# Attention steps re-ordered on TensorE: two bursts of max pieces, scores of four heads together, values and sums adjacent

## What was changed

Each step had four slots of pieces, of 1, 3, 4 and 4 twelfths; it now has two, of one half each. The scores of all four heads stand together, with the four mask matmuls of a diagonal step ahead of the four score matmuls, and wait for both exponentials of the step before, where each pair of heads waited for its own. The values and the sums follow each other with no piece between. VectorE's four quarter inversions in steps 5 and 6 stand behind both slots.

```diff
-SLOTS = (0, 1, 4, 8, 12)
+SLOTS = (0, 1, 2)
...
-                            if t in (5, 6) and slot in (1, 3):
+                            if t in (5, 6):
-                                invert(u, 0, (t - 5) * 2 + slot // 2)
+                                invert(u, 0, (t - 5) * 2 + slot)
...
-            def scores(u, t, hp):
+            def scores(u, t):
                 qb, kt = STEPS[t]
                 first = first_query(t)
-                if t == 0 and hp == 0:
+                diag = kt * P >= qb * QB
+                if t == 0:
                     pe.wait_ge(mrow_placed, u.at(16, 16))
-                if t == 0 and hp == 1 and exists(u.plus(2)):
-                    pe.wait_ge(qk_read, u.plus(2).at(2, 1))
-                if t > 0:
-                    pe.wait_ge(exp_done, u.at(2 * NS, 2 * t + hp - 1))
-                diag = kt * P >= qb * QB
+                    if exists(u.plus(2)):
+                        pe.wait_ge(qk_read, u.plus(2).at(2, 1))
+                else:
+                    pe.wait_ge(exp_done, u.at(2 * NS, 2 * t))
                 if diag:
-                    for i in range(2):
-                        nc.tensor.matmul(s_bank[hp][:, i, first:first + P], ident_b[:], hide_q[:], ...)
-                for h in (2 * hp, 2 * hp + 1):
-                    mm = nc.tensor.matmul(s_bank[hp][:, h % 2, first:QB], ...)
-                mm.then_inc(s_filled, 1)
+                    for h in range(GH):
+                        nc.tensor.matmul(s_bank[h // 2][:, h % 2, first:first + P], ident_b[:], hide_q[:], ...)
+                for h in range(GH):
+                    mm = nc.tensor.matmul(s_bank[h // 2][:, h % 2, first:QB], ...)
+                    if h % 2:
+                        mm.then_inc(s_filled, 1)
...
-                scores(u, 0, 0)
-                scores(u, 0, 1)
+                scores(u, 0)
                 for t in range(NS):
-                    if t + 1 < NS:
-                        scores(u, t + 1, 0)
                     pieces(u, t, 0)
                     if t + 1 < NS:
-                        scores(u, t + 1, 1)
+                        scores(u, t + 1)
                     pieces(u, t, 1)
                     weigh(u, t, pv_bank)
-                    pieces(u, t, 2)
                     weigh(u, t, den_bank)
-                    pieces(u, t, 3)
```

More of the change, by code:

```diff
@@ L1610, in pieces @@
                     piece(u.plus(1), c)
-            def scores(u, t, hp):
+            def scores(u, t):
                 qb, kt = STEPS[t]
                 first = first_query(t)
-                if t == 0 and hp == 0:
+                diag = kt * P >= qb * QB
+                if t == 0:
                     pe.wait_ge(mrow_placed, u.at(16, 16))
-                if t == 0 and hp == 1 and exists(u.plus(2)):
-                    pe.wait_ge(qk_read, u.plus(2).at(2, 1))
-                if t > 0:
-                    pe.wait_ge(exp_done, u.at(2 * NS, 2 * t + hp - 1))
-                diag = kt * P >= qb * QB
-                if diag:
-                    for i in range(2):
-                        nc.tensor.matmul(s_bank[hp][:, i, first:first + P], ident_b[:], hide_q[:], start=True, stop=False,
-                                         skip_group_check=True)
-                for h in (2 * hp, 2 * hp + 1):
-                    mm = nc.tensor.matmul(s_bank[hp][:, h % 2, first:QB], ks[0:3 * HD + 1, u.g % 2, h, kt * P:(kt + 1) * P],
+                    if exists(u.plus(2)):
+                        pe.wait_ge(qk_read, u.plus(2).at(2, 1))
+                else:
+                    pe.wait_ge(exp_done, u.at(2 * NS, 2 * t))
+                if diag:
+                    for h in range(GH):
+                        nc.tensor.matmul(s_bank[h // 2][:, h % 2, first:first + P], ident_b[:], hide_q[:], start=True,
+                                         stop=False, skip_group_check=True)
+                for h in range(GH):
+                    mm = nc.tensor.matmul(s_bank[h // 2][:, h % 2, first:QB], ks[0:3 * HD + 1, u.g % 2, h, kt * P:(kt + 1) * P],
                                           qs[0:3 * HD + 1, u.g % 2, h, qb * QB + first:(qb + 1) * QB],
                                           start=not diag, stop=True, skip_group_check=True)
-                mm.then_inc(s_filled, 1)
+                    if h % 2:
+                        mm.then_inc(s_filled, 1)
             def weigh(u, t, bank):
```

## The program it belongs to

```
x = x + 0.5 * ffn(layernorm(x))      # x: 8 x 1024 x 512 float32; ffn routes each token to 2 of 8 experts
x = x + attention(layernorm(x))
x = x + 0.5 * ffn(layernorm(x))

def attention(x):                    # 16 heads of 32, weights rounded to three values per group of 128
    q, k, v = split_heads(x @ wq.T), split_heads(x @ wk.T), split_heads(x @ wv.T)
    q, k = rope(q), rope(k)
    scores = where(causal, -inf, q @ k.T * 32 ** -0.5)
    y = softmax(scores) @ v
    return join_heads(y) @ wo.T
```

## Baseline

| what | value |
|---|---|
| time, median of 3 runs | 3862.99 us |
| time of the profiled execution, and its span | 3872.26 us, 3870.5 us |
| TensorE matmul busy | 3326.5 us (86%) |
| VectorE, ScalarE, GpSimd busy | 2192.8, 1346.2, 976.4 us |
| stretch 800 to 1600 us, in attention: TensorE busy, VectorE busy, ScalarE busy | 742.46, 460.97, 289.16 us |
| granted TensorE clock in that stretch | 0.94 of full speed |
| 1600 to 2400 us: TensorE busy, granted clock | 744.95 us, 0.94 |

### Its profile

One profiled execution on the slowest core, in us unless ns is written; L12 is line 12 of the kernel. 1 busy time (PEld: TensorE's weight loads), 2 busy tenths in 40 slices (PEclk: granted clock), 3 DMA queues, 4 the chain that ended last, 5 costly groups with the idle time before them and its releaser, 6 DMA issues. The chain is left out here.

```text
span 3870.5 us, 61412 instructions
## 1 busy us (share of the span) xinstructions
PE 3326.5 (86%) x20954; PEld 2187.7 (57%) x20954; DVE 2192.8 (57%) x4479; ACT 1346.2 (35%) x2396; POOL 976.4 (25%) x926
## 2 busy tenths in 40 slices
PE   5639996999999999899999999999998777739998
PEld 4438885645544545545545544544543455528887
DVE  6766665466466466465365466456445244466665
ACT  5503332143243343343242243243233333313333
POOL 4325552211111112111111111111110232214554
PEclk6669998789899999999898899899898888869999
DMA  8623332432422423433423422422422444313331
GB/s 285 234 28 99 107 101 89 133 114 87 139 83 86 140 83 101 124 87 101 120 88 87 133 83 87 138 83 86 118 72 56 158 154 152 119 12 97 106 104 47
DMA packets 196029, 417.98 MB, mean 108 GB/s; under 512 B 39750, under 2 KB 48966, under 8 KB 195680
## 3 DMA queue, kind: packets, MB, share of 16 engines
q1 hardware_dynamic: 166592, 346.36, 30.3%
q0 software_dynamic: 29120, 67.45, 5.5%
HBM read 267.79 MB, written 174.33 MB: 114 GB/s over the span
## 5 line engine op out<-in xcount | busy, mean ns | idle before, releaser
L1472 DVE TENSOR_REDUCE att_mxp<-banks 128x1 f32<-128x512 f32 (+3 forms) x1536 | 800.1, 550 | 777.0 <-PE banks L1593 770.7
L1368 ACT ACTIVATE att_probs<-banks 128x1024 f32<-128x1024 f32 (+3 forms) x768 | 585.1, 811 | 1019.0 <-PE banks L1630 1016.9
L1593 PE MATMUL banks<-att_ks,att_qs 96*128 96x512 f32 (+3 forms) x1536 | 599.0, 441 | 5.7 <-DVE att_mxp L1472 5.7
L1630 PE MATMUL banks<-att_qs,att_ks 97*128 97x512 f32 (+3 forms) x1536 | 446.0, 395 | 0.2 <-ACT att_probs L1368 0.2
L1591 PEld LDWEIGHTS banks<-att_hide_k,att_ident_b 128*128 128x128 bf16 x1024 | 102.1, 100 | 548.9 <-DVE att_mxp L1472 354.1
L1311 POOL TENSOR_TENSOR att_ra<-att_ra,att_roped_hi 128x512 fp32r<-128x512 f32 x128 | 160.6, 1275 | 989.0 <-ACT att_roped_hi L1353 989.0
L1650 PE MATMUL banks<-att_probs,att_v 128*32 128x512 f32 (+3 forms) x3072 | 361.7, 546 | 0.3 <-ACT att_acc L1376 0.3
L1593 PEld LDWEIGHTS banks<-att_ks,att_qs 96*128 96x128 f32 x1536 | 310.2, 213 | 90.9 <-DVE att_mxp L1472 61.0
L1650 PE MATMUL banks<-att_probs,att_ones 128*32 128x512 f32 (+3 forms) x3072 | 347.4, 527 | 0.0
L1591 PE MATMUL banks<-att_hide_k,att_ident_b 128*128 128x128 bf16 x1024 | 246.3, 241 | 91.9 <-DMA att_ks<-rope_tmp 75.2
L1630 PEld LDWEIGHTS banks<-att_qs,att_ks 97*128 97x128 f32 x1536 | 272.2, 207 | 26.8 <-ACT att_probs L1368 10.4
(11 more groups left out here) (224 smaller groups left out, 5749.2 us busy)
## 6 DMA issues: line engine op xcount, KB each, us to landing
att_qs<-rope_tmp SPq DMA_DIRECT2D x96, 512.0 KB, 6.9
att_ks<-rope_tmp SPq DMA_DIRECT2D x96, 512.0 KB, 12.8
ffn_route_x<-x SPq DMA_DIRECT2D x32, 1024.0 KB, 6.8
x_rows<-ffn_route_x SPq DMA_DIRECT2D x32, 1024.0 KB, 6.3
att_wqk<-weight_parts SPq DMA_DIRECT2D x32, 1024.0 KB, 13.6
rope_tmp<-att_roped_hi SPq DMA_DIRECT2D x64, 512.0 KB, 3.1
rope_tmp<-att_ra SPq DMA_DIRECT2D x64, 512.0 KB, 3.0
att_xt<-x SPq DMA_DIRECT2D x16, 1024.0 KB, 16.6
```

What stands on the lines that cost most here:

```text
L1368: nc.scalar.activation(probs[:, t % 2, 2 * hp:2 * hp + 2, first:QB], s_bank[hp][:, :, first:QB], ACT.Exp, scale=SCALE).then_inc(exp_done, 1)
L1472: nc.vector.tensor_reduce(mxp[:, h, c % len(PIECES):c % len(PIECES) + 1], w_bank[c % 2][:, 0:k1 - k0], AX.X, ALU.max).then_inc(mx_read, 1)
L1593: nc.tensor.matmul(bank[:, 0:k1 - k0], qs[0:3 * HD, u.g % 2, h, i * P:(i + 1) * P], ks[0:3 * HD, u.g % 2, h, k0:k1], start=not diag, stop= ...
L1630: mm = nc.tensor.matmul(s_bank[hp][:, h % 2, first:QB], ks[0:3 * HD + 1, u.g % 2, h, kt * P:(kt + 1) * P], qs[0:3 * HD + 1, u.g % 2, h, qb ...
```

## Expected

It took TensorE as the bound in attention. Costs of 6.2 us against 3.2 saved gave 3 us a unit, 95 us over 32 units, cut to 55 by granted clock: 3918 us, range 3835 to 3985.

## Timing with the edit

New time over old: 1.0323, so slower.

The changed kernel takes 3996.18 us, the median of 4 runs (3994.01 to 3997.11), against 3864.84 us for the kernel before in the same comparison: 131 us more, a ratio of 1.0323, 95% interval 1.0284 to 1.0362. Its profiled execution spans 3995.4 us.

The account below looks back on a forecast made before the run.

Parts of the forecast that it names:

- the clock: Whole kernel: TensorE idles more, so some of the 95 us comes back as granted clock, leaving 55 us.
- the savings: TensorE's boundaries between matmul groups in attention: about 3.2 us saved of each unit.
- The third piece waits: Bursts of three on two banks: third piece waits 0.4 us on average, 11 stalls, 4.5 to 5 us a unit.
- Adjacent values and sums: TensorE, values followed by sums with no piece between: about 0.15 us less a step.
- masks in front: TensorE, masks ahead of the scores in the eight diagonal steps: 0.1 us less in each.
- fewer piece groups: TensorE, pieces gathered into fewer groups: another 0.6 us saved a unit.
- Waiting for both exponentials: Scores at a unit's start, waiting for both exponentials: lose about 0.3 us.
- Two inversions in the gap: Two inversions in the short gap between the bursts of pieces: about 1 us more a unit.

Follow-up runs that it names:

- the other one of the same program: The kernel before with its slot table edited to (0, 0, 4, 8, 12), which gives each slot the same pieces: 3862.17 us, ratio 1.0013.

## Looking back

### Why the prediction had the direction right and the size wrong

The main cause of the loss is that three pieces of max scores now follow each other where only two banks take them. A unit has ten such bursts. In one of them two pieces go out together at 1320.20 us, and the third starts at 1321.50, after TensorE has stood idle for 0.56 us. Over 1600 us of attention TensorE waits 4.8 us a unit for these reductions, 0.5 before. Put into the old order, with the scores left in pairs, bursts of three cost 2.4 of the 3.2 per cent (3944.76 us); and with the reductions cut to 64 columns the changed kernel, its order untouched, took 3852.47 us, beside 3833.39 us for the old one with the same cut.

Perfetto Trace Analysis in the Trainium skill, in its section on Optimization Strategy, says that the same gap repeating on the engine that should be saturated can mean too little PSUM for the next tile. The trace agrees in this: the gap is TensorE's, it comes at the third piece of a burst, and VectorE, which frees the bank, is busy for only 55% of the span. No run here adds a third bank.

The prediction said 3918 us, 55 more than before, in a range of 3835 to 3985; it is 3996, 131 more. Two of its steps failed, the clock and the savings, each by 40 us or more. Its steps:

- **The third piece waits, 4.5 to 5 us a unit.** Right, though by other parts: it counted eleven stalls of 0.4 us, and there are ten, since a step of 384 columns puts only two pieces in a burst. Six pieces of a full step take 2.88 us to the groups behind them, against 1.82 in pairs; five full steps make 5.3 us, of which about half a microsecond is due to the inversions.
- **Adjacent values and sums and masks in front save 0.15 us a step and 0.1 us a diagonal step, fewer piece groups 0.6 us a unit; in all 3.2 us.** Failed: about twice too large. The values give back 0.12 us a step and the sums 0.02, and only behind the steps in which a piece had stood between them; the masks give back 0.07 to 0.08 in steps of 512, 384 and 256 columns and nothing in the narrowest. Summed over a unit's steps that is about 1.7 us, so 1.5 us a unit or 48 us in all were counted that never came. The 0.6 us for fewer groups of pieces had no row under it; whatever they give back is already inside the 2.88 us above.
- **Waiting for both exponentials costs 0.3 us at a unit's start.** Too small. From the first scores to the first values it is 3.47 us before and 4.44 after, and TensorE's waits for ScalarE rise from 1.2 to 2.1 us a unit. At a unit's start no piece stands by to fill the time: TensorE idles until both exponentials of the first step are done (1.56 us in the unit at 1295 us), and only then writes the second step's scores.
- **Two inversions in the gap cost 1 us.** Too large: moved away, they took half a microsecond from the waits, and the time did not change beyond its interval (3989.29 us). The granted clock was lower in that run, 0.922 against 0.933, so its time does not show what they cost.
- **Some 40 of 95 us come back as granted clock, since TensorE is idle more.** Failed: nothing came back. TensorE is indeed idle more, but over the 31 units the granted clock is 0.933 before and 0.933 after, and over whole executions it is 0.901 in the kernel before (median of 19) and 0.899 to 0.902 in the four of the changed one. With bursts of three and the scores in pairs it does rise, to 0.943 over the units and 0.906 over whole executions; with the scores joint as well that rise is gone.

The terms as measured, 5.3 for the bursts and 1.0 at the unit's start less 1.7 saved, give 4.6 us a unit, where 4.09 was measured; the terms are medians and the pace is a mean. With no return by the clock, the prediction's own sum of 3 us a unit would have been 95 us, or 3958, still inside its range; the other 36 us are the net of the remaining terms, above all the savings that were too large. That the third piece's wait came out at its size is in part luck, since a smaller number of stalls was each a little longer.

Values and sums side by side do save nearly what was looked for at each of their boundaries. The TensorEngine Tiling (Array Packing) page of the Trainium skill, under Key Properties, says that changing the tiling mode drains the array; the values and the sums share one mode, strips of 32 output rows, and the trace agrees in direction, 0.88 us to the next start where it was 1.00. No run here separates a drain from the weight load that stands behind it.

What stays open is the share of the joint scores. With scores joint and the pieces in three slots of a third, so that no burst is above two, the kernel took 3929.97 us, a ratio of 1.0194. The kernel before has its pieces in the same thirds, since its first slot of one twelfth rounds to no piece in any step. Against it a unit shows 0.9 us more of waits for ScalarE and a granted clock of 0.915 instead of 0.933; small differences in the order of pieces and inversions were not separated from the scores. In the changed kernel, where the bursts of three are there as well, the joint scores add 0.8 per cent to what bursts of three cost with scores in pairs, again with more waits for ScalarE and a lower clock, 0.933 against 0.943. If length times clock is taken for the length at full clock, an estimate, they cost 0.5 to 0.8 us a unit in either, and the bursts 3.0 to 3.3. But with VectorE's work cut the clock went the other way, 0.938 in the changed kernel against 0.929, and the whole of the change costs 0.3 per cent. Why the kernels with joint scores met a lower clock in the first two cases and not in the third was not settled.

### What to carry to other kernels

Count how many tiles a producer writes in a row against the banks that take them. Here bursts as long as the number of banks left 0.5 us of waits in a unit of 72 us, and the first tile beyond it waited until the first reduction of the burst had ended, though the consumer was idle nearly half of the time. A regrouping that saves 0.1 us at a boundary has to be charged with the waits that the work between had covered. Where a table of fractions is rounded to whole tiles, print what it gives before naming what an edit of it does: a change of it may change nothing. Take no return from the clock into a sum unless a run or a row shows it for that kind of idle time.

### What the runs showed of the hardware that was not expected

The same wait can be followed by very different stretches at the lower clock level. In the kernel with joint scores and pieces in thirds, TensorE waits 4.5 us for the DMA that places keys, and the clock is at half, 1.2 GHz, for the 24 us that follow:

```profile
1496.00:1500.00 4.00, 2.44 (x22) 1.25 (x24) 1.53 (x3) 3.11 (x4) 2.39 (x2) 1.00 1.03 216
1500.00:1504.00 4.00, 0.81 (x8) 0.00 (x0) 0.00 (x0) 1.17 (x3) 2.62 (x3) 0.98 1.02 214
1504.00:1528.00 24.00, 22.67 (x110) 11.40 (x114) 7.31 (x15) 6.77 (x10) 0.00 (x0) 0.51 0.26 99
1528.00:1532.00 4.00, 3.96 (x26) 1.62 (x18) 3.11 (x6) 1.86 (x2) 0.00 (x0) 1.00 0.00 0
```

In the changed kernel the same wait, 5.1 us, is followed by some 10 us:

```profile
1300.00:1304.00 4.00, 0.75 (x4) 0.66 (x4) 0.21 (x1) 0.00 (x0) 0.60 (x1) 0.59 1.01 305
1304.00:1308.00 4.00, 4.00 (x21) 2.44 (x24) 1.76 (x4) 1.08 (x2) 0.00 (x0) 0.50 0.97 379
1308.00:1312.00 4.00, 4.00 (x29) 2.06 (x25) 1.02 (x3) 0.57 (x2) 0.00 (x0) 0.63 0.00 2
1312.00:1316.00 4.00, 3.67 (x44) 2.10 (x36) 2.35 (x5) 2.35 (x4) 0.00 (x0) 1.00 0.00 0
```

From 760 to 2960 us, stretches of 17 us or more at half clock occur seven times in the profiled execution before, six times in the other one of the same program, and seven times with joint scores and bursts of two. They occur not once in the changed kernel or in the one with bursts of three and scores in pairs, whose mean clock from 760 to 2960 us, 0.947, is the highest of all; there none is longer than 14 us. By the estimate that half clock costs half of the time, a stretch of 20 to 24 us costs 10 to 12. In the one shown TensorE is busy for 22.67 of the 24 us, so its length is not explained by TensorE standing idle in it. Its cause is open.
